# Another order of the stages ahead of attention in a graph transformer layer

### What does this kernel compute?

```
xn = layernorm(x)                               # x: 1250 nodes x 512, in f32
h  = xn @ W1                                    # 512 -> 256
for each of three graph layers:                 # 256, 128, 128 wide
    out = segment_sum(h[s] * (dinv[s] * dinv[d])[:, None], d) + b   # edges and self loops
    h   = relu(out) @ W_next
graph = concat(x1, x2, x3) @ W4.T + b4
q, k, v = xn @ qkv_w.T                          # 8 heads of 64
w(tok)  = exp(-|tok - centers|^2 * inv_var) * eff_amps   # 16 splats a head, for q and for k
attn    = softmax(qw @ kw.T / temp);  mix = (attn @ v) @ out_w.T
x = x + graph + mix
x = x + top-2-of-8-experts feed-forward(layernorm(x))
```

### What was edited?

The stages ahead of attention are put in another order, and their work is divided anew.

- `prelude` replaces the constants, the normalisation and the edge preparation: x comes in five loads of two tiles, each tile is normalised, turned, split and multiplied by W1 in turn, and between tiles VectorE does a piece of the edge preparation. GpSimd clears the adjacency in ten pieces. The v weights are turned and split at the end.
- `edges` keeps the picking and the loop of 25 batches, and puts five of the values' 120 products behind each batch. Picking uses three key columns and operands of type f32r, in place of two of f32.
- `graph_and_splats` is the graph stage with the splats' small operands made in it; the spread of the inverse roots of the degrees stands at its start.
- `attention_codes` is the codes stage without values and W1; two row maxima instead of one are put into each of steps 8 to 22, and none is left for after the steps.
- `attention` loads x again, as one transfer of 2.5 MB, for the last stage.

```diff
+def prelude(nc, a, ident, ones, x_hi, x_lo, projected, v_hi, v_lo, adj, keys, group_of, group_col, rounds_i, eps):
...
+        @block.sync
+        def _(sp):
+            for n in range(loads):
+                sp.dma_start(x_tiles[:, 2 * n:2 * n + 2, :], x[2 * n * R:2 * (n + 1) * R, :].rearrange("(t p) n -> p t n", p=R)).then_inc(x_in[n], 16)
+            for j in range(blocks):
+                if j >= 2:
+                    sp.wait_ge(s["v_turned"], j - 1)
+                sp.dma_start(raw[:, j % 2, :], a["L0_mix_qkv_w"][2 * width + 128 * j:2 * width + 128 * (j + 1), :]).then_inc(raw_in[j % 2], 16)
...
+            for t in range(tiles):
+                nc.gpsimd.memset(adj[:, t, :], 0.0).then_inc(s["cleared"], 1)
+                pool.wait_ge(s["cleared"], t + 1)
+                nc.gpsimd.tensor_copy(adj[0:R, t, t * R:(t + 1) * R], ident[0:R, 0:R]).then_inc(s["diagonal"], 1)
...
+            act.wait_ge(s["zeroed"], 3)
+            for t in range(tiles + 3):
+                if t < tiles:
+                    root_of(t)
+                if 1 <= t <= tiles:
+                    unit_of(t - 1)
+                if 2 <= t <= tiles + 1:
+                    high_of(t - 2)
+                if t >= 3:
+                    rows_out(t - 3)
...
+            for t in range(tiles + 2):
+                if t < tiles:
+                    stats_of(t)
+                if 1 <= t <= tiles:
+                    scale_of(t - 1)
+                if t >= 2:
+                    low_of(t - 2)
+                if t == 1:
+                    split_w1()
+                if t == 2:
+                    group_ranges()
+                if t == 3:
+                    nearest_groups()
+                if t == 4:
+                    whole_parts()
+                if t == 5:
+                    edge_keys()
+                if t == 6:
+                    first_groups()
+                if t == 8:
+                    count_rounds()
+            for j in range(blocks):
+                dve.wait_ge(s["v_hi_ready"], j + 1)
+                nc.vector.tensor_tensor(v_half(v_lo, j), v_view(j), v_half(v_hi, j).bitcast(F32), ALU.subtract).then_inc(s["v_lo_ready"], 1)
...
+def edges(nc, keys, group_of, group_col, rounds_i, ident, ones, adj, dinv, x_hi, x_lo, v_hi, v_lo, values):
...
+    products = 3 * blocks
+    per_batch = -(-tiles * products // batches)
...
+                for bank, first, last_key in ((6, 0, 0), (7, 1, 2)):
+                    for key in range(first, last_key + 1):
+                        for g in range(per_row):
+                            last = nc.tensor.matmul(ps[0:R, bank, 0:visits], keys[:, key, g, :], pick[:, g, :],
+                                                    start=(g == 0 and key == first), stop=(g == per_row - 1 and key == last_key))
                     last.then_inc(picked, 1)
+
+                def value(n):
+
+                    t, m = divmod(n, products)
+                    if m == 0:
+                        pe.wait_ge(rows_out, rows + (t + 1))
+                    b, m = divmod(m, 3)
+                    left, right = ((x_hi, v_hi), (x_hi, v_lo), (x_lo, v_hi))[m]
+                    last = nc.tensor.matmul(ps[0:R, t % 2, 0:width], left[:, b, t * R:(t + 1) * R], right[:, b, :],
+                                            start=(b == 0 and m == 0), stop=(b == blocks - 1 and m == 2), skip_group_check=True)
...
                 for b in range(batches):
                     pe.wait_ge(hot_ready, done + (b + 1))
                     pe.wait_ge(added, done + (b + 1))
...
                     last.then_inc(counted, 1)
+                    for n in range(b * per_batch, min((b + 1) * per_batch, tiles * products)):
+                        value(n)
...
+def graph_and_splats(nc, adj, dinv, weights, biases, projected, graph_hi, graph_lo, ident, a, center_hi, center_lo, columns, part_mask,
+                     head_sum, inv_temp):
...
+            for t in range(tiles):
+                rows(0, t)
+            scale(0)
+            move_centers()
+            scale(1)
+            read_masks()
+            for t in range(tiles):
+                rows(1, t)
+            weigh_centers()
+            scale(2)
+            for t in range(tiles):
+                rows(2, t)
+            scale(3)
...
+def attention_codes(nc, a, center_hi, center_lo, columns, part_mask, head_sum, ident, x_hi, x_lo, q_codes, k_codes):
...
+    first_max = 3 * 2 + 2
+    last_max = first_max + maxima // 2 - 1
...
             for n in range(steps + 2):
                 if n < steps:
                     project(n)
+                if first_max <= n <= last_max:
+                    maximum(2 * (n - first_max))
                 if n >= 2:
                     measure(n - 2)
                 u, c = divmod(n, 3)
-                if n < steps and c == 1 and u < blocks:
-                    turn(place[units + u])
                 if n < steps and c == 2 and u + 2 < units:
-                    turn(place[u + 2])
-                if 9 <= n < steps:
-                    maximum(n - 9)
-            left = iter(range(steps - 9, maxima))
-            pe.wait_ge(s["w1_lo_ready"], 1)
-            for done in range(2 * tiles):
...
+                    turn(u + 2)
+                if first_max <= n <= last_max:
+                    maximum(2 * (n - first_max) + 1)
...
-def attention(nc, q_codes, k_codes, values, inv_temp, ident, ones, splats, graph_w, out_w, mixer_hi, mixer_lo, mixed_lo):
+def attention(nc, x, x_tiles, q_codes, k_codes, values, inv_temp, ident, ones, splats, graph_w, out_w, mixer_hi, mixer_lo, mixed_lo):
...
             load(0)
             load(1)
+            sp.dma_start(x_tiles[:, :, :], x.rearrange("(t p) n -> p t n", p=R)).then_inc(s["x_in"], 16)
```

More of the change, by code:

```diff
@@ L48, with spans @@
 BATCH = 5
-def adjacency(nc, src, dst, ident, ones, adj, dinv, dinv_row):
-    n_nodes = adj.shape[2]
+def spans(width, step):
+    return [(a, min(a + step, width)) for a in range(0, width, step)]
+PAIR = 128
+CODES = 64
+THIRD = 418
+HALF = THIRD // 2
+def prelude(nc, a, ident, ones, x_hi, x_lo, projected, v_hi, v_lo, adj, keys, group_of, group_col, rounds_i, eps):
+    x, graph_w1 = a["x"], a["L0_gnn_W1"]
+    n_nodes, width = x.shape
     tiles = n_nodes // R
-    groups = src.shape[0] // R
-    per_row = 4
+    blocks = width // 128
+    hidden = graph_w1.shape[1]
+    groups = a["src"].shape[0] // R
+    per_row = keys.shape[2]
     rows_in = groups // per_row
@@ L59, in adjacency @@
     codes = tiles * WINDOW
[L60 to L64, removed]
-    with ExitStack() as ctx:
-        sb, banks, sem = tools(nc, ctx, "adjacency")
+    loads = tiles // 2
+    with ExitStack() as ctx:
+        sb, banks, sem = tools(nc, ctx, "prelude")
+        sem = cleared_semaphores(nc, ctx, "prelude")
+        x_tiles = sb("x_tiles", [R, tiles, width])
+        w1 = sb("w1", [128, blocks, hidden])
+        w1_hi = sb("w1_hi", [128, blocks, hidden], F32R)
+        w1_lo = sb("w1_lo", [128, blocks, hidden], F32R)
+        raw = sb("raw", [128, 2, width])
+        stats = sb("stats", [R, 2, 6])
+        moments = sb("moments", [R, tiles, 2])
+        root = sb("root", [R, tiles])
+        scale = sb("scale", [R, tiles])
+        less = sb("less", [R, tiles])
+        eps_col = sb("eps_col", [R, 1])
+        unit = sb("unit", [R, 2, width])
         src_i = sb("src_i", [rows_in, per_row, R], I32)
@@ new lines, in prelude, with turned_view, v_view, v_half @@
+        s = {name: sem(name) for name in names.split()}
+        x_in = [sem(f"x_in_{n}") for n in range(loads)]
+        raw_in = [sem(f"raw_in_{n}") for n in range(2)]
+        block = ctx.enter_context(nc.Block())
+        def turned_view(t):
+            return ps[:, t % 2, 0:blocks * R].rearrange("p (k n) -> p k n", n=R)
+        def v_view(j):
+            return ps[:, 4 + j % 2, :].rearrange("p (k n) -> p k n", n=128)
+        def v_half(whole, j):
+            return whole[:, :, j * 128:(j + 1) * 128]
@@ new lines, in _, with turn, project @@
+        @block.tensor
+        def _(pe):
+            def turn(t):
+                pe.wait_ge(s["unit_ready"], t + 1)
+                if t >= 2:
+                    pe.wait_ge(s["lo_ready"], t - 1)
+                for k in range(blocks):
+                    last = nc.tensor.transpose(turned_view(t)[:, k, :], unit[:, t % 2, k * 128:(k + 1) * 128], ident[0:R, 0:R])
+                last.then_inc(s["turned"], 1)
+            def project(t):
+                pe.wait_ge(s["w1_lo_ready"], 1)
+                pe.wait_ge(s["lo_ready"], t + 1)
+                if t >= 2:
+                    pe.wait_ge(s["rows_out"], t - 1)
+                at = slice(t * R, (t + 1) * R)
+                for k in range(blocks):
+                    for m, (left, right) in enumerate(((x_hi, w1_hi), (x_hi, w1_lo), (x_lo, w1_hi))):
+                        last = nc.tensor.matmul(ps[0:R, 2 + t % 2, 0:hidden], left[:, k, at], right[:, k, :], start=(k == 0 and m == 0),
```

(214 more changed lines are left out.)

786 lines of the change are left out of this document (289 added, 497 removed).

### Where does the old version spend its time?

How to read it: one execution, slowest core, us unless ns; L and a number is a source line. 1 busy time by engine, 2 the same in 40 slices (tenths; PEclk the granted TensorE clock), 3 DMA queues, 4 the chain that set the end, 5 groups by cost and what they waited for, 6 DMA issues and landing times. The chain is left out here.

```text
span 1060.1 us, 12880 instructions
## 1 busy us (share of the span) xinstructions
PE 847.8 (80%) x4973; PEld 566.3 (53%) x4973; DVE 571.9 (54%) x880; ACT 273.7 (26%) x406; POOL 246.9 (23%) x187
## 2 busy tenths in 40 slices
PE   0179999905666699979898989949986999999993
PEld 0059887702556455533333333337773677777771
DVE  2447874354999101117676672117457565655566
ACT  1137553200000000025555556601122011111122
POOL 1000000060000011105667675844371000000004
PEclk9999999965555699889999998969997999999997
DMA  1121000000000000000000002121000011011002
GB/s 43 61 65 55 20 1 1 1 13 1 1 1 1 9 1 1 0 20 5 10 16 10 16 10 57 37 59 40 1 20 20 20 40 39 20 40 40 20 2 95
DMA packets 24888, 24.19 MB, mean 23 GB/s; under 512 B 9114, under 2 KB 17338, under 8 KB 24839
## 3 DMA queue, kind: packets, MB, share of 16 engines
q1 hardware_dynamic: 24743, 23.36, 7.6%
q10 hardware_dynamic: 96, 0.16, 0.0%
HBM read 18.25 MB, written 2.56 MB: 20 GB/s over the span
## 5 line engine op out<-in xcount | busy, mean ns | idle before, releaser
L1117 POOL TENSOR_TENSOR attention_both<-attention_prob 125x836 f32<-125x836 f32 x60 | 118.0, 1973 | 100.2 <-ACT attention_prob L1138 100.2
L1704 PE MATMUL finish_ps<-parts_mixed_lo,parts_graph_hi 128*125 128x512 f32 x480 | 120.0, 403 | 24.3 <-DVE layer_x_tiles L1498 12.2
L1138 ACT ACTIVATE attention_prob<-attention_ps,mixing_inv_temp 125x836 f32<-125x836 f32 x120 | 114.8, 958 | 82.6 <-PE attention_ps L1223 78.7
L1704 PEld LDWEIGHTS finish_ps<-parts_mixed_lo,parts_graph_hi 128*125 128x125 f32 x480 | 87.5, 187 | 56.2 <-issue 18.5
L1235 PE MATMUL attention_ps<-attention_prob,layer_values 125*32 125x418 f32 x960 | 115.3, 554 | 1.4 <-ACT attention_prob L1138 1.2
L1174 DVE TENSOR_REDUCE attention_part_max<-attention_ps 125x2 f32<-125x836 f32 x90 | 89.2, 1026 | 48.0 <-PE attention_ps L1259 48.0
L548 PE MATMUL graph_ps<-edges_adj,early_projected 125*128 125x500 f32 (+1 forms) x240 | 87.9, 528 | 4.7 <-DMA graph_bias<-in_L_gnn_b 4.7
L1498 DVE SCALAR_TENSOR_TENSOR layer_x_tiles<-finish_ps,finish_share,layer_x_tiles 125x512 f32<-125x512 f32 x80 | 59.3, 748 | 43.4 <-PE finish_ps L1704 43.4
L1601 ACT ACTIVATE finish_affine<-finish_ps,finish_bias 128x500 f32<-128x500 f32 (+1 forms) x48 | 29.0, 609 | 194.4 <-PE finish_ps L1695 189.2
L298 PE MATMUL adjacency_ps<-adjacency_code_hot,adjacency_row_hot 125*128 125x100 f16 x500 | 50.9, 273 | 27.8 <-DVE adjacency_code_hot L259 27.8
L548 PEld LDWEIGHTS graph_ps<-edges_adj,early_projected 125*128 125x128 f32 x240 | 46.7, 196 | 45.2 <-issue 38.6
(11 more groups left out here) (294 smaller groups left out, 1536.9 us busy)
## 6 DMA issues: line engine op xcount, KB each, us to landing
finish_raw<-in_L_ffn_W SPq DMA_DIRECT2D x16, 512.0 KB, 3.8
codes_raw<-in_L_mix_qkv_w SPq DMA_DIRECT2D x12, 256.0 KB, 2.7
attention_spread<-attention_inverse SPq DMA_DIRECT2D x96, 26.1 KB, 1.8
layer_x_tiles<-in_x SPq DMA_DIRECT2D x1, 2500.0 KB
out<-layer_x_tiles SPq DMA_DIRECT2D x10, 250.0 KB
attention_raw<-in_L_gnn_W SPq DMA_DIRECT2D x4, 256.0 KB, 3.9
attention_raw<-in_L_mix_out_w SPq DMA_DIRECT2D x4, 256.0 KB, 2.8
codes_w<-in_L_gnn_W SPq DMA_DIRECT2D x1, 512.0 KB, 4.9
```

Source lines behind the costliest of these rows:

```text
L1117: nc.gpsimd.tensor_tensor(both[:, b % 2, :, :], prob[:, 2 * b % 4, :, :], prob[:, 2 * b % 4 + 1, :, :], ALU.add).then_inc(s["both_ready"], 1)
L1138: nc.scalar.activation(prob[:, n % 4, :, :], ps[0:R, bank:bank + 2, 0:THIRD], ACT.Exp, scale=inv_temp[:, 0:1]).then_inc(s["prob_ready"], 1)
L1704: last = nc.tensor.matmul(ps[0:R, 6 + t % 2, :], h[:, k, at], w[:, k, :], start=(k == 0 and i == 0), stop=(k == k2 - 1 and i == 2))
```

### What were the times without the change?

| what | value |
|---|---|
| time, median of 3 runs | 1060.73 us (1058.71 to 1060.8) |
| the profiled execution: its own time | 1061.92 us |
| the profiled execution: span | 1060.1 us |
| TensorE (PE) busy | 847.8 us (80%) |
| VectorE (DVE) busy | 571.9 us (54%) |
| ScalarE (ACT) busy | 273.7 us (26%) |
| GpSimd (POOL) busy | 246.9 us (23%) |
| attention's first load is issued at | 472.57 us |

### Did it help?

New time over old: 0.9618, so faster.

The changed kernel takes 1018.48 us (median of 3 runs, 1015.2 to 1024.97), against 1060.73 us before. The ratio is 0.9618, 95% interval 0.954 to 0.9695. It is faster by 42 us, where 73 us had been forecast; the time lies just above the forecast range. The profiled execution has a span of 1016.6 us.

What follows compares the result with a forecast made beforehand. Before attention, stages run one after another, each with a different limit; attention and the last stage keep their time. Terms -46, -42, +8 and +7 sum to -73 us, giving 988 us, range 962 to 1018.

Steps and rivals of the forecast that it cites:

- The code stage: Codes, 163 to 214 us: TensorE's 51 us stretch disappears, 15 maxima moved into the code steps cost +9; -42 us.
- The stages ahead of the adjacency loop: Before the loop, 0 to 71 and 214 to 266 us: 123 us become about 66 plus 11 of picking; -46 us.
- The loop: Adjacency loop with the values' products added: 105 us if TensorE stays at half clock, near 80 if it lifts; +8 us.
- Small operands, barriers, reload of x: Small operands made in the graph stage, further barriers and loading x again: about +7 us.
- The rival that the prediction named: Prelude chain without overlap doubles, loop stays at half clock, code steps stretch on VectorE: about 1070 us; slower given 0.03.

### Why was the prediction right in direction and wrong in size?

**Main cause.** The change put two row maxima into each of 15 code steps, and VectorE reduced the first of them only after the split of the step's projection. Both maxima use the same two PSUM banks, so TensorE had to wait for that reduction once a step, 27.9 us in all, and in about half of the steps it also ran a stretch at the lower of its two clocks. With VectorE's first reduction moved ahead of the split, and nothing else changed, the kernel took 982.87 us in place of 1018.48 us; forecast had been 988 us.

**The code stage (forecast: 51 us of TensorE disappear, 15 reductions cost 9 us because VectorE becomes the limit, -42 us).** The first half was right: values and the W1 product left the stage. The step that failed is the price of the 15 maxima. It was taken from VectorE's load alone (68.9 of 92 us busy, and 15 times 1026 ns more, together 84.3), and no wait between the engines was in it. Load was not the limit: VectorE was busy 68.3 of 119 us in these steps. The limit was the order within one step. The stage took 150.7 us from its first load to the next stage's, 5.0 us less than the 155.7 us before. With 51 us gone and the maxima at no price it would have taken 104.7 us, so by this count their price was 46 us and not 9. With the reduction moved the stage took 115.2 us, a price of 10.5 us, and VectorE's busy time in the steps was about the same (66.8 us). So the forecast price holds for the right order only. The old kernel with only the two maxima a step put in shows the same loss: 1099.89 us, 40 us more. With one maximum a step and 15 behind the steps the changed kernel took 999.82 us.

The Trainium skill, "PSUM — Partial Sum Buffer", section "Engine vs sequencer instructions", says that the queues of VectorE and ScalarE are strictly first in, first out. The trace agrees: a reduction whose operand was ready by about 344.3 us started at 346.38 us, behind a split that itself waited 1.98 us for ScalarE.

**The clock.** Before the wait of 2.07 us, TensorE's products of 128x418 started 0.19 us apart, after it 0.35 us, at a granted clock of 0.50, the lower of the two levels (1.2 GHz; 1.00 is 2.4 GHz). Over the steps the granted clock was 0.88. It fell with seven of the 15 waits only, and the length of the wait does not tell which: behind one of 1.61 us it fell, behind one of 2.09 us it did not. When the waits were filled with 120 products that nobody reads, the clock was 1.00 and the kernel 11.0 us faster, at 1007.52 us. The clock was a second cost that hung on the first. The Trainium skill, "TensorE: Matmul & The Clock Gate", section "HAM oscillation — how this bites in real kernels", describes a loop in which a wait for a transfer in each pass lets the clock fall in every single one. This trace agrees in part: its waits are for VectorE, and seven of the 15 went with a fall.

**The stages ahead of the adjacency loop (forecast: 123 us become 77, -46 us).** The length of the new stages was right: the loop starts at 77.9 us. What they replace was overstated. The bounds 71 and 214 us left out the code stage's own head and tail (64.8 to 71 us, and 214 to 220.5 us), 12.7 us that belong to the code stage. What was replaced took 111.5 us, and the saving was 33.6 us. The cast of 11.7 us that ran beside GpSimd's long fill takes 0.4 us now, as expected.

**The loop (forecast +8 us).** The loop went from 78.3 to 79.7 us, though 120 products of 512 columns were added to it. The granted clock was 0.96 in place of 0.50, so TensorE had room for them, and VectorE, busy 76.1 of 78 us, still sets the pace. That the added products lifted the clock is likely but not shown: no run left them out of this loop.

**Small operands, barriers, reload of x (forecast +7 us).** Little of this was seen. The way from the loop to the graph stage became 4.3 us shorter, the graph stage 1.2 us longer, attention and finish 3.1 us shorter; why, no run tells.

**The sum.** The code stage saved 37.0 us less than forecast (5.0 in place of 42) and the stages ahead of the loop 12.4 us less (33.6 in place of 46). The loop and the rest came out 19.8 us better: -4.8 in place of +15. From -73 this gives -43.4 us, within 0.1 us the difference of the two profiled spans (1060.1 and 1016.6 us). So errors that cancelled in part kept the miss small, and that is luck. It also helped the 982.87 us with the reduction moved to lie so near the 988 us. The rival that the prediction named (a first stage without overlap, a loop at half clock and code steps that stretch on VectorE, together about 1070 us) did not come: the first two were as forecast or better, and the steps stretched, but by a wait and not by VectorE's load.

### What carries over to other kernels?

When work is moved into the gaps of a step, busy time tells whether there is room, but not whether it fits: follow one step through each engine's order, and ask for each shared buffer which instruction frees it and what stands ahead of that instruction on its engine. A reduction that frees a bank belongs where its engine would otherwise wait, not behind the work that this wait is for. A stretch in which no engine is full and TensorE's mean granted clock lies between its two levels was the sign of such a wait here (86.53 of 119 us, clock 0.88). Work from elsewhere that fills TensorE's idle time can be nearly free: the 120 products of the values made the adjacency loop 1.4 us longer.

### What was not expected of the hardware?

Twice, added work on TensorE cost little or even saved time. With five products a batch in the adjacency loop the granted clock was 0.96 in place of 0.50, and the loop became 1.4 us longer. And 120 products that nobody reads in the code steps raised the clock from 0.88 to 1.00 and saved 11.0 us. Waits of about 2 us, once a step, were enough for the granted clock to fall to 0.50, but in seven of the 15 steps only.
